# Batch 0's expert routing and placement moved into the last attention turn of layer 0

## The edit

- Within the last turn, batch 0's layer norm moves from steps 20 and 24 to steps 12 to 15; its transposes follow at 15 and 18, its routing products at 19 and 22, rows 24, top-two 25, ranking 27, placement 28, and its first three scatters at 32, 34 and 35. The other 13 scatters stand behind the turn.
- Batch 1 goes through the same functions behind the turn, with banks of its own; its ranking stands ahead of the first up projection on TensorE, its placement ahead of the first hidden tile on VectorE.
- The router weights are loaded and split within the last turn; the constants of the sort are made there by GpSimd.
- The down weights' loads are issued by ScalarE instead of SyncE, behind the last turn. The first tile's load waits for the four routing products (`s_rt`).
- Buffers change places in SBUF so that what batch 0 needs lies free in the last turn.

```diff
-        EARLY_LN = {20: 0, 24: 1}
+        SUMS0_AT, APPLY0_AT = {12: 0, 13: 1}, {14: 0, 15: 1}
+        T0_AT, R0_AT, ROWS0_AT, ROUTE0_AT, RANK0_AT, PLACE0_AT = {15: 0, 18: 1}, {19: 0, 22: 1}, 24, 25, 27, 28
+        SORT_AT, SCATTER_AT = 20, (32, 34, 35)
...
# SyncE, in the turn
+                if nb is None:
+                    sp.wait_ge(s_stack[1], 64 * g + 64)
+                    sp.wait_ge(s_stackb[1], 32 * g + 32)
+                    for dst, src in ((wr_raw[:], wr), (rb[:], rbias.partition_broadcast(P)), (gbs[:], gb.partition_broadcast(P))):
+                        sp.dma_start(dst, src).then_inc(s_in1, 16)
# SyncE, behind the turn
             sp.wait_ge(s_jobfree, ATT0_JOBS + 2)
-            for dst, src in ((wr_raw[:], wr), (rb[:], rbias.partition_broadcast(P)), (gbs[:], gb.partition_broadcast(P))):
-                sp.dma_start(dst, src).then_inc(s_in1, 16)
             sp.dma_start(flat(b1r), b1).then_inc(s_b1, 16)
             sp.dma_start(flat(b2s), b2.partition_broadcast(P)).then_inc(s_b1, 16)
             sp.wait_ge(s_wst, 16 * E0 * PIECES)
-            for e in range(E0):
-                sp.dma_start(wdn[:, e].rearrange("p s k n -> p s (k n)"),
-                             wsplit[e, NC:].rearrange("s p k n -> p s (k n)")).then_inc(s_wdn, 16)
             sp.wait_ge(s_sorted, 3)
...
+                if j == 0:
+                    sp.wait_ge(s_rt, GR)
                 if i == 0:
                     sp.wait_ge(s_sct[b], 16 * 2 * TB)
# GpSimd, in the turn
-                    if nb is None and s - AHEAD + 1 in EARLY_LN:
-                        rstds(pool, 4 * EARLY_LN[s - AHEAD + 1])
+                    if nb is None and s - AHEAD + 1 in SUMS0_AT:
+                        rstds(pool, 4 * SUMS0_AT[s - AHEAD + 1])
+                    if nb is None and s == SORT_AT:
+                        sort_constants(g)
+                    if nb is None and s in SCATTER_AT:
+                        scatter_tokens(SCATTER_AT.index(s))
# GpSimd, behind the turn
+            for n in range(len(SCATTER_AT), 2 * TB):
+                if n == 13:
+                    rstds(pool, TB, TB)
+                scatter_tokens(n)
             pool.wait_ge(s_wb, 1)
             nc.gpsimd.partition_all_reduce(wscale[:, 4:8], wscale[:, 0:4], P, RMAX).then_inc(s_wbr, 1)
-            pool.wait_ge(s_sorted, 3)
-            pool.wait_ge(s_pref, 16 * 2 * B)
-            for t in range(TB):
-                for k in range(2):
-                    scatter_tokens(t, k)
# ScalarE
+                    if nb is None and at in T0_AT:
+                        group_hi(0, T0_AT[at])
+                    if nb is None and at in R0_AT:
+                        copy_group(R0_AT[at])
...
+            act.wait_ge(s_jobfree, ATT0_JOBS + 2)
             act.wait_ge(s_wst, 16 * E0 * PIECES)
+            for e in range(E0):
+                nc.scalar.dma_start(wdn[:, e].rearrange("p s k n -> p s (k n)"),
+                                    wsplit[e, NC:].rearrange("s p k n -> p s (k n)")).then_inc(s_wdn, 16)
+            for g in range(GR // 2, GR):
                 group_hi(0, g)
+            for g in range(GR // 2, GR):
                 copy_group(g)
# VectorE, in the turn
-                    if nb is None and s in EARLY_LN:
-                        normalise(dve, X, Y, 4 * EARLY_LN[s], 4, s_xn)
+                    if nb is None and s in SUMS0_AT:
+                        ln_sums(dve, X, 4 * SUMS0_AT[s], 4)
+                    if nb is None and s in APPLY0_AT:
+                        ln_apply(dve, X, Y, 4 * APPLY0_AT[s], 4, s_xn)
+                    if nb is None and s == min(T0_AT):
+                        split_router()
+                    if nb is None and s - 1 in T0_AT:
+                        group_lo(0, T0_AT[s - 1])
+                    if nb is None and s == ROUTE0_AT:
+                        route_batch(0)
+                    if nb is None and s == PLACE0_AT:
+                        place_batch(0)
# VectorE, behind the turn
             dve.wait_ge(s_jobfree, ATT0_JOBS + 2)
             ln_sums(dve, X, TB, TB)
...
+            route_batch(1)
...
             for j in range(2):
                 slot_lo(j)
                 destinations(j)
+            place_batch(1)
             hidden(0)
# TensorE, in the turn
+                    if nb is None and s in T0_AT:
+                        pe.wait_ge(s_maxrow, 2 * g + 2)
+                        transposes(0, T0_AT[s])
+                    if nb is None and s in R0_AT:
+                        route_group(R0_AT[s])
+                    if nb is None and s == ROWS0_AT:
+                        logits_to_rows(rows_bank[0], LT0, 0, TB, 2)
+                    if nb is None and s == RANK0_AT:
+                        ranking(0)
# TensorE, behind the turn
+            transposes(0, 2)
+            transposes(0, 3)
             for g in range(2, GR):
                 route_group(g)
-            logits_to_rows(LT0, GR)
+            logits_to_rows(rows_bank[1], LT0, TB, TB, GR)
...
             slot_turn(0)
             slot_turn(1)
+            ranking(1)
             up(0)
```

More of the change, by code:

```diff
@@ L115, in sb0 @@
             return st0.enter_context(nc.sbuf_tensor(name, shape, dt))
+        lat = {k: sb0("lat_" + k, [P, B, NC, NKP], F32R) for k in "hl"}
+        wqk_raw = sb0("wqk_raw", [P, NC, 2, P])
+        wqk = {k: sb0("wqk_" + k, [P, NC, 2, P], F32R) for k in "hl"}
+        Q = {k: sb0("Q_" + k, [P, T], F32R) for k in "hl"}
+        K = {k: sb0("K_" + k, [P, NKP], F32R) for k in "hl"}
         with ExitStack() as early:
@@ L194, in sb1 @@
             return st1.enter_context(nc.sbuf_tensor(name, shape, dt))
-        b1r = sb1("b1r", [P, E0, FC])
+        LT0 = sb1("LT0", [E0, GR, HALF])
+        sort16 = sb1("sort16", [P, 2 * P + NT * E0], F16)
+        consts = sb1("consts", [P, TB + SLOTS])
+        work = sb1("work", [P, 640 + TILES * E0])
+        etab = sb1("etab", [P, TILES])
+        etu = sb1("etu", [P, TILES], U32)
+        pos = sb1("pos", [P, 2, NT])
+        posu = sb1("posu", [P, 2, NT], U32)
+        cums = sb1("cums", [P, 4, B, E0 + 4])
         wscale = sb1("wscale", [P, 16])
@@ L521, in program @@
         slot_banks = [ps[:, 6, 0:D], ps[:, 7, 0:D]]
-        ranks = ps[:, 0, 0:B * (TB + 1) * E0].rearrange("p (b t e) -> p b t e", b=B, e=E0)
+        route_bank = [ps[0:E0, i, :] for i in (4, 4, 2, 3)]
+        rows_bank = [ps[:, i, 0:TB * E0] for i in (2, 4)]
+        ranks = [ps[:, i, 0:(TB + 1) * E0].rearrange("p (t e) -> p t e", e=E0) for i in (3, 5)]
         score1 = [ps[0:S, 3, :], ps[0:S, 4, :]]
@@ L864, in _, with sort_constants, scatter_tokens @@
             split(wo_raw, wo, s_wo_raw, 0, s_wo)
+            def sort_constants(g):
+                pool.wait_ge(s_stack[1], 64 * g + 64)
+                pool.wait_ge(s_stackb[1], 32 * g + 32)
+                nc.gpsimd.iota(iota8[:], pattern=[[1, E0]], base=0, channel_multiplier=0,
+                               allow_small_or_imprecise_dtypes=True).then_inc(s_const, 1)
+                for b in range(B):
+                    nc.gpsimd.iota(YT[:, TB * b:TB * b + TB, D:D + 1], pattern=[[P, TB], [0, 1]], base=0, channel_multiplier=1,
+                                   allow_small_or_imprecise_dtypes=True).then_inc(s_sortc, 1)
+                nc.gpsimd.iota(thresh, pattern=[[P, TB]], base=0, channel_multiplier=0,
+                               allow_small_or_imprecise_dtypes=True).then_inc(s_sortc, 1)
+                nc.gpsimd.iota(tileno, pattern=[[1, SLOTS]], base=0, channel_multiplier=0,
+                               allow_small_or_imprecise_dtypes=True).then_inc(s_sortc, 1)
+                nc.gpsimd.memset(allone, 1.0).then_inc(s_sortc, 1)
+                nc.gpsimd.memset(tri, 1.0).then_inc(s_sortc, 1)
+                pool.wait_ge(s_sortc, 6)
+                nc.gpsimd.affine_select(out=tri, in_=tri, compare_op=ALU.is_ge, fill=0.0, base=-1,
+                                        pattern=[[1, P]], channel_multiplier=-1).then_inc(s_sortc, 1)
+            def scatter_tokens(n):
+                b, r = divmod(n, 2 * TB)
+                t, k = TB * b + r // 2, r % 2
+                if r == 0:
+                    pool.wait_ge(s_sorted, 3 * b + 1)
+                if n == 0:
+                    pool.wait_ge(s_pref, 16 * 2 * B)
+                nc.gpsimd.indirect_dma_start(out=xslots[b][:, :],
+                                             out_offset=bass.IndirectOffsetOnAxis(ap=posu[:, k, t:t + 1], axis=0),
+                                             in_=YT[:, t, :], in_offset=None).then_inc(s_sct[b], 16)
             def turn(b, i, g, nb):
@@ L1075, in _, with group_hi, copy_group @@
             values(0, 5)
+            def group_hi(z, g):
+                for k in (2 * g, 2 * g + 1):
+                    c, b, h = TJOBS[k]
+                    act.wait_ge(s_tj, XJ * z + k + 1)
+                    nc.scalar.copy(XT["h"][:, c, b, PAD + HALF * h:PAD + HALF * h + HALF], t_banks(z, g)[k % 2]) \
```

(147 more changed lines are left out.)

132 lines of the change are left out of this document (25 added, 107 removed).

## The program it belongs to

```python
x = x + xattn0(ctx, layernorm(x))              # 16 heads
t = layernorm(x)
logits = t @ Wr.T + br                         # 8 experts
top_v, top_i = top_k(logits, 2)
top_w = softmax(top_v)
o_e = relu(t @ W1[e].T + b1[e]) @ W2[e].T + b2[e]
x = x + layernorm0(t + sum_k top_w[k] * o_{top_i[k]}) # gamma, beta
# layer 1: causal cross attention, then top-2 of 8 gated experts and a convolution
```

## Baseline

| | us |
|---|---|
| median of three runs | 1792.37 (1791.41 to 1794.11) |
| profiled execution, its own time | 1794.92 |
| span of its profile | 1793.2 |
| TensorE busy | 1548.0 (86%) |
| VectorE busy | 1238.0 (69%) |
| GpSimd busy | 898.2 (50%) |
| ScalarE busy | 705.9 (39%) |

### Profiler output for the unedited kernel

One profiled execution on the slowest core, in us unless ns is written; L12 is line 12 of the kernel. 1 busy time (PEld: TensorE's weight loads), 2 busy tenths in 40 slices (PEclk: granted clock), 3 DMA queues, 4 the chain that ended last, 5 costly groups with the idle time before them and its releaser, 6 DMA issues.

```text
span 1793.2 us, 44866 instructions
## 1 busy us (share of the span) xinstructions
PE 1548.0 (86%) x18016; PEld 1271.2 (71%) x18016; DVE 1238.0 (69%) x2496; ACT 705.9 (39%) x1313; POOL 898.2 (50%) x861
## 2 busy tenths in 40 slices
PE   1889999999999999999999986299998855888798
PEld 0677787778777777777887764299987833565587
DVE  8758777777777577778777776244478676555775
ACT  1334444444444444444444442155544514232122
POOL 4246555655664255665566552477555616222322
PEclk9999999999999999999999997599999965655699
DMA  9125333533352224353335315577775481600101
GB/s 218 37 59 130 90 79 94 131 86 83 95 130 65 69 62 107 94 131 75 93 94 131 81 46 199 212 260 265 243 259 203 143 167 16 111 9 1 36 12 36
DMA packets 83378, 199.60 MB, mean 111 GB/s; under 512 B 17740, under 2 KB 40836, under 8 KB 82790
## 3 DMA queue, kind: packets, MB, share of 16 engines
q1 hardware_dynamic: 79430, 186.47, 39.0%
q0 software_dynamic: 3744, 10.26, 1.5%
HBM read 104.47 MB, written 39.72 MB: 80 GB/s over the span
## 4 chain that ended last, share of the span: by engine, by line
PE 50%; DVE 21%; POOL 7%; ACT 6%; DMA 6%; issue 5%; DVEq 1%; ACTq 0%; SPq 0%; POOLq 0%
PE ps L1937 20%; PE ps L2036 10%; PE ps L1970 5%; PE ps L2016 5%; PE ps L2017 5%; DMA latf<-wexp 4%; POOL PR L871 3%; DVE PR L1430 3%; ACT hf L1186 2%; POOL wst L883 2%; DVE hf L1622 2%; ACT hs_h L1188 2%; DVE mxs L1364 2%; PE ps L2314 1%; DMA QS<-NM 1%
## 5 line engine op out<-in xcount | busy, mean ns | idle before, releaser
L871 POOL TENSOR_TENSOR PR<-PT 128x512 f16<-128x512 f32 (+1 forms) x416 | 441.1, 1070 | 425.5 <-ACT PT L1094 424.6
L1094 ACT ACTIVATE PT<-ps 128x512 f32<-128x512 f32 (+1 forms) x576 | 323.9, 596 | 367.3 <-PE ps L2017 367.0
L2036 PE MATMUL ps<-V_h,PT 128*128 128x65 f16 (+1 forms) x2304 | 325.3, 197 | 27.6 <-DVE PR L1430 21.9
L2036 PE MATMUL ps<-V_l,PT 128*128 128x65 f16 (+1 forms) x2304 | 320.7, 195 | 0.0
L2036 PE MATMUL ps<-V_l,PR 128*128 128x65 f16 (+1 forms) x2304 | 319.1, 195 | 0.0
L2036 PE MATMUL ps<-V_h,PR 128*128 128x65 f16 (+1 forms) x2304 | 318.6, 195 | 0.0
L2036 PEld LDWEIGHTS ps<-V_h,PT 128*128 128x128 bf16 (+1 forms) x2304 | 227.0, 99 | 122.8 <-issue 48.0
L1364 DVE TENSOR_REDUCE mxs<-ps 128x1 f32<-128x736 f32 x256 | 235.0, 918 | 48.3 <-PE ps L1970 48.2
L2016 PE MATMUL ps<-QA,KA 128*128 128x512 f32 (+1 forms) x576 | 248.3, 431 | 5.5 <-DMA QB<-maxT 4.9
L2017 PE MATMUL ps<-QB,KB 65*128 65x512 f32 (+1 forms) x576 | 231.4, 402 | 0.0
L2036 PEld LDWEIGHTS ps<-V_l,PT 128*128 128x128 bf16 (+1 forms) x2304 | 229.1, 99 | 0.7
(11 more groups left out here) (352 smaller groups left out, 3620.0 us busy)
## 6 DMA issues: line engine op xcount, KB each, us to landing
wup<-wsplit SPq DMA_DIRECT2D x46, 1024.0 KB, 5.3
QA<-Q_h SPq DMA_DIRECT2D x64, 256.0 KB, 4.6
latf<-wexp SPq DMA_DIRECT2D x32, 512.0 KB, 4.4
wsplit<-wst SPq DMA_DIRECT2D x32, 512.0 KB, 2.9
KA<-K_h SPq DMA_DIRECT2D x32, 275.5 KB, 3.1
KA<-K_l SPq DMA_DIRECT2D x32, 275.5 KB, 4.0
KB<-K_h SPq DMA_DIRECT2D x32, 275.5 KB, 5.4
QB<-Q_l SPq DMA_DIRECT2D x32, 256.0 KB, 5.5
```

Source lines behind the costliest of these rows:

```text
L871: nc.gpsimd.tensor_tensor(PR[0:m, s % RING, :], PT[0:m, s % RING, :], upper(s)[0:m], ALU.subtract).then_inc(s_rem_pool, 1)
L1094: nc.scalar.activation(PT[0:m, s % RING, :], score_banks[s % 2][0:m], ACT.Exp, scale=HD ** -0.5).then_inc(s_exp, 1)
L2036: mm = nc.tensor.matmul(pv_bank[:, q, :], p, v, start=(kt == 0 and q == 0 and k == 0), stop=(kt == KT - 1 and k == 3), skip_group_check=True)
```

## Forecast, written ahead of the run

The prediction took the kernel to be bound, where the change acts, by a serial stretch between last head and experts. Saving 34 us there less 12 in the last turn gave 22 us less: 1770 us, 8 times in 10 between 1757 and 1783.

## Timing with the edit

Faster: a run takes 0.87% less time than it did.

| | before | changed |
|---|---|---|
| median of nine runs each, us | 1795.94 (1791.41 to 1799.1) | 1780.76 (1773.34 to 1785.25) |
| profiled execution, own time, us | 1794.92 | 1784.18 |
| span of its profile, us | 1793.2 | 1782.4 |

The ratio of changed to before is 0.9913, with a 95% interval of 0.9894 to 0.9933: faster by 0.87%, about 15.6 us of 1795.94; the two medians lie 15.2 us apart. The three first runs of the kernel before had given 1792.37; the ratio is taken over all nine.

The account below looks back on a forecast made before the run.

Parts of the forecast that it names:

- The turn, forecast 12 us longer: Last attention turn: batch 0's added work on TensorE and VectorE, with little usable idle time, lengthens it by 12 us.
- The serial stretch, forecast to fall from 56.8 to 23 us: Batch 1's last residual add to first up projection: batch 0's share leaves, saving 34 us.
- an estimated 9 us from batch 1's top-two to the up projection: End of the stretch: top-two of one batch, tile load, split and ranking take 9 us.
- adverse case: Last turn grows over 35 us from handover stalls, down weights on a second queue delay first tiles: about 1798 us; slower 0.04.
- the scatters, as forecast: Between routing and first tile: batch 0's sixteen scatters leave the stretch, GpSimd issuing those remaining off the path.
- the routing term: Last residual add to end of routing: 20.2 us shrinks to about 14, with half the routing products and some router-weight wait gone.

## Review

### Why the prediction was right in its direction and too large in its size

**The main cause.** The kernel became faster because GpSimd's sixteen scatters of batch 0 no longer stand between the routing and the first expert tile. They take about 20 us one after the other. With everything of the change kept, but the scatters held until batch 1's experts were chosen, the first up projection began 50.1 us behind the last residual add instead of 29.6, and the kernel took 1.0018 times as long as before instead of 0.9913. Routing and placing batch 0 within the last attention turn is what makes the early scatters possible; it does not pay by itself.

**The turn, forecast 12 us longer: right in size.** From its first to its last residual add it grew from 59.13 to 69.66 us, by 10.5. The forecast came from about 10 us of new work on TensorE and 9 to 10 on VectorE, engines that had little usable idle time; they were busy 8.6 and 8.8 us more. Why the turn grew is not shown beyond that. Placing the transposes two steps later gave 68.99 us, but where TensorE had idled 2.5 us for the layer norm it now idled 2.5 us for a split on GpSimd. The mean granted clock of the turn fell too, from 0.89 to 0.83, which the forecast did not have. No run parts the work, the idle time and the clock.

**The serial stretch, forecast to fall from 56.8 to 23 us: too small by 6.6.** This is the time from batch 1's last residual add to the first up projection. It fell to 29.6, so 27.2 us were saved where I had 34. The forecast had two terms. The second, an estimated 9 us from batch 1's top-two to the up projection, measured 7.7. The first was the one mis-sized: the 20.2 us of normalising, transposing and routing were to shrink to 14, with batch 0's share gone, and measured 21.8. So all of the 27.2 us were saved behind the routing, and none within it.

**What held the routing.** ScalarE issued the eight loads of down weights in 13.7 us, two of them alone taking 5.66 and 4.12, and could not cast batch 1's transposes meanwhile: the first cast came 13.8 us behind the last residual add. With SyncE issuing instead, it came at 8.3, and the routing products ended 14.3 us behind the add instead of 20.2. In the kernel before, moving the issue to ScalarE alone costs 0.3%. The prediction named the down weights only in its adverse case and put nothing for them into this term.

**Why moving the issue back gains nothing.** Two further waits stand right behind it. The first is the traffic. In the kernel before, the first tile's load landed 2.0 us after its issue, from its chain of waits:

```profile
1151.36 2.03 DMA xs<-xslots
```

The 8.4 MB of down weights had been loaded by then, under the routing and the scatters. In the changed kernel the same bytes met the tile loads. The DMA line of the window from 1095 to 1160 us of the changed kernel, 40 slices of 1.6 us each, GB/s:

```profile
GB/s 81 81 0 323 163 81 99 145 89 84 248 255 373 406 444 394 419 412 429 408 411 411 406 413 399 394 400 411 411 398 407 329 420 282 354 330 16 63 396 364
```

From the 13th slice on, the engines move about 410 GB/s without a pause until the experts run. In the kernel before there was the same plateau, from 1106 to 1125 us, and behind it 5 GB/s, one tile's up weights, and the scatters' 80 to 180 GB/s, ahead of the tile loads:

```profile
GB/s 0 0 0 30 158 281 381 413 413 418 408 413 413 411 411 413 406 408 411 219 5 5 60 401 413 178 81 142 102 81 107 137 81 81 81 163 116 416 399 407
```

So in the changed kernel the first tile took 5.8 us from issue to use, the second 2.7 us more, and the up projection waited for both. With SyncE issuing the down weights, the first tile's load took 16.9 us behind them in one queue, and the up projection came 4.3 us later than in the changed kernel (1784.5 us, ratio 0.9927, with an interval that overlaps the changed kernel's). With only half of the weights ahead of the tiles, the first up projection came 4 us earlier and the third tile no earlier (45.4 us behind the last residual add, 45.1 in the changed kernel; ratio 0.9934). Three arrangements of the same bytes came to within about 0.2% of one another. The Trainium skill, "DMA: Bandwidth & Descriptors", section "Issuing engines are not separate DMA queues", says that transfers issued by ScalarE, SyncE or GpSimd run on the same 16 DMA engines and interleave; the traces agree, about 410 GB/s on the plateau whoever issues. It also calls the issuing time usually small; here it was 13.7 us of a stretch of 29.6, and the measurement decides.

The second wait is the weight scales. VectorE computes them ahead of batch 1's top-two, and they need one reduction on GpSimd. In both runs with SyncE issuing, that reduction began 5 us after its input was ready, about 8 us after the last scatter, and the top-two began 20.0 and 20.3 us behind the add, hardly before the changed kernel's 21.8. No run moved the reduction. Nor did one drop the wait that keeps the first tile's load behind batch 1's routing products, which held it 5.6 us in the changed kernel.

**The sum.** 27.2 us saved in the stretch, less 10.5 in the turn and about 1 at the first two tiles, makes 15.8 us at the third tile; the ratio of the kernels' times gives 15.6. The prediction had 34 less 12, or 22, and 1770 us; 1780.8 was measured, within the range of 1757 to 1783. The direction came from the scatters, as forecast. That the time still lies in the range is in part luck: the routing term missed by 7.8 us, and an estimate that was 1.3 us too high and a turn 1.5 us shorter than forecast made up for some of it. No run took the down weights' bytes away, so how much of the missing time they cost in all is argued from the issuing and the tile loads and not measured by itself.

### What to carry to other kernels

When a serial stretch is cut, list what else ran hidden under it, above all transfers: their bytes over the plateau rate (here 8.4 MB at 410 GB/s, 20 us) are an estimate of the time that they now take in the open, and loads that used to land in 2 us can queue behind them (5.8 and 16.9 us here). Look for an engine with nothing to compute to issue bulk loads, but check which wait stands next: here the issue held ScalarE for 13.7 us, and moving it gained nothing. A serial chain of many small issues can be worth starting early from half of the data, even if preparing it lengthens the stage before: here 10.5 us were paid for 27.2.

### What was unexpected of the hardware

One transfer's issue can hold an engine far longer than the others: of eight like transfers of 1 MB, the issues took 0.44 to 5.66 us on ScalarE in the changed kernel. All eight took 11.3 us on SyncE, both before and with the issue put back there, and 11.7 to 13.7 us on ScalarE. The long ones on ScalarE were the last two of the eight (5.66 and 4.12 us; 2.52 and 5.81 us with ScalarE issuing in the kernel before). Where SyncE issued only four of them ahead of the tiles, the four took 2.5 us.

VectorE can be held by GpSimd for several instructions. In the last turn of the changed kernel, a split of 77x512 elements that takes about 0.69 us took 3.27; the timelines of VectorE and GpSimd:

```profile
1096.55 3.27 DVE L1534 TENSOR_TENSOR PR<-PT 77x512 f16<-77x512 f32 x1 [1.10 <-ACT PT L1124]
```
```profile
1096.01 0.96 POOL L902 DMA_INDIRECT xslots<-Y,posu  x1 [0.30 <-issue]
1097.00 2.26 POOL L927 TENSOR_TENSOR wst<-latf,wst 128x512 f16<-128x512 f32 x2
```

It ended 0.56 us after GpSimd's two splits had. The Trainium skill, "SBUF — State Buffer", section "SBUF: two separate sides", says that VectorE and GpSimd share a pair of ports under an exclusive lock held for a whole instruction; the row fits that, though VectorE's instruction begins 0.45 us before the first of the two splits, with a scatter still running, and it then waits for both. With no scatters in the turn the same split took 0.73 us, though it too lay beside GpSimd's two splits, and the turn was 0.9 us shorter, within a total of 10.5, so this is no main cause.
